# Causal attention rewritten: score stacks in two row halves, V products in rounds over two banks, the mask in the instruction of the maximum

**Trace summary.** One profiled execution on the slowest core, in us unless ns is written; L12 is line 12 of the kernel. 1 busy time (PEld: TensorE's weight loads), 2 busy tenths in 40 slices (PEclk: granted clock), 3 DMA queues, 4 the chain that ended last, 5 costly groups with the idle time before them and its releaser, 6 DMA issues. The chain is left out here.

```text
span 2992.9 us, 57536 instructions
## 1 busy us (share of the span) xinstructions
PE 2648.5 (88%) x17048; PEld 1967.6 (66%) x17048; DVE 1863.1 (62%) x3330; ACT 1468.1 (49%) x2810; POOL 471.2 (16%) x417
## 2 busy tenths in 40 slices
PE   6699999999999999985786488859999999999999
PEld 5555555555555555544674274848899999999988
DVE  5576666666666666636765456454666666666664
ACT  3356666666666666653443111123566666666632
POOL 0100000000000000003766417254000000000062
PEclk9789999999999999997797689679999999999999
DMA  4511111111111111110000200423355555555541
GB/s 158 162 23 23 22 22 22 22 22 22 22 22 22 22 22 22 22 34 29 14 14 7 28 0 0 176 76 113 119 183 184 182 183 183 183 183 183 187 147 60
DMA packets 149179, 233.85 MB, mean 78 GB/s; under 512 B 14278, under 2 KB 94336, under 8 KB 145816
## 3 DMA queue, kind: packets, MB, share of 16 engines
q1 hardware_dynamic: 132264, 205.23, 23.8%
q0 software_dynamic: 6144, 16.79, 1.8%
q10 hardware_dynamic: 10608, 10.23, 1.0%
HBM read 171.32 MB, written 49.81 MB: 74 GB/s over the span
## 5 line engine op out<-in xcount | busy, mean ns | idle before, releaser
L595 DVE TENSOR_REDUCE maxes<-ps_m 128x1 f32<-128x512 f32 (+3 forms) x1280 | 732.6, 601 | 383.9 <-PE ps_m L702 196.7
L659 ACT ACTIVATE probs<-ps_s 128x512 f32<-128x512 f32 (+1 forms) x1280 | 644.5, 549 | 446.9 <-PE ps_s L719 217.0
L719 PE MATMUL ps_s<-q_stack,k_stack 128*128 128x512 f32 (+1 forms) x1280 | 550.2, 433 | 4.9 <-ACT probs L659 4.7
L699 PE MATMUL ps_m<-k_stack,q_stack 96*128 96x512 f32 (+3 forms) x1280 | 513.7, 405 | 25.5 <-DMA k_stack<-q_k_hi 25.1
L719 PEld LDWEIGHTS ps_s<-q_stack,k_stack 128*128 128x128 f32 x1280 | 245.9, 193 | 295.9 <-ACT probs L659 254.6
L735 PE MATMUL ps_o<-probs,v_stack 128*32 128x512 f32 (+1 forms) x2560 | 339.3, 562 | 0.5 <-ACT probs L659 0.5
L148 PE MATMUL ex_ps_y<-moe_dnh,moe_hh 128*128 128x256 f32 x880 | 257.7, 293 | 48.9 <-DVE moe_hl L2023 48.6
L699 PEld LDWEIGHTS ps_m<-k_stack,q_stack 96*128 96x128 f32 x1280 | 253.5, 198 | 49.6 <-issue 25.3
L2139 ACT ACTIVATE moe_silu<-ex_ps_g 128x512 f32<-128x512 f32 (+1 forms) x259 | 137.2, 530 | 296.5 <-PE ex_ps_u L150 179.8
L149 PE MATMUL ex_ps_y<-moe_dnl,moe_hh 128*128 128x256 f32 x880 | 249.3, 283 | 0.0
L150 PE MATMUL ex_ps_y<-moe_dnh,moe_hl 128*128 128x256 f32 x880 | 249.3, 283 | 0.0
(11 more groups left out here) (246 smaller groups left out, 5223.7 us busy)
## 6 DMA issues: line engine op xcount, KB each, us to landing
moe_up<-in_w_up SPq DMA_DIRECT2D x123, 512.0 KB, 5.8
moe_dn<-in_w_down SPq DMA_DIRECT2D x41, 896.0 KB
moe_up<-in_w_up SPq DMA_DIRECT2D x41, 362.0 KB, 4.1
slots_in<-moe_zero SPq DMA_DIRECT2D x39, 256.0 KB, 2.0
moe_rows<-slots_in SPq DMA_DIRECT2D x39, 256.0 KB, 6.5
slots_out<-moe_y ACTq DMA_DIRECT2D x39, 256.0 KB, 4.3
q_k_hi<-qkh SPq DMA_DIRECT2D x8, 1024.0 KB, 4.2
q_k_lo<-qkl SPq DMA_DIRECT2D x8, 1024.0 KB, 6.4
```

The lines of the kernel that those rows point to most:

```text
L595: dve.reduce_max(maxes[:, i, c:c + 1], ps_m[:, (u + x) % 3, 0:w], AX.X).then_inc(max_used, PER_MAX)
L659: act.activation(probs[:, t % (2 * TPC), q0:], ps_s[:, (u + t) % 3, q0:], ACT.Exp, scale=SCALE)\
L699: mm = pe.matmul(ps_m[:, (u + x) % 3, 0:w], q_st[u][0:MROW, i * P:(i + 1) * P], k_st[u][0:MROW, c * CT:c * CT + w], start=True, stop=not d ...
L719: mm = pe.matmul(out[:, q0:], k_st[u][:, kt * P:(kt + 1) * P], q_st[u][:, c * CT + q0:(c + 1) * CT], start=True, stop=diag < 0)
```

**Timings so far.**

- median of 3 runs: 3001.64 us (2997.54 to 3002.05)
- profiled execution: 2995.15 us, span 2992.9 us
- PE / DVE / ACT / POOL busy over the span: 88% / 62% / 49% / 16%
- 160 to 360 us: PE, DVE, ACT busy: 199.46, 134.07, 119.82 us of 200
- 110 to 160 us (before the steady part of attention): PE, DVE busy: 24.79, 28.59 us of 50
- 1160 to 1360 us (attention ends): PE busy: 180.70 us of 200

**Reference program.**

```python
qkv = (x @ qkv_w + qkv_b).reshape(b, s, 3, h, hd)       # b, s, d = 2, 2048, 256; h, hd = 16, 16
q, k, v = (qkv[:, :, 0], qkv[:, :, 1], qkv[:, :, 2])
logits = jnp.einsum('bqhd,bkhd->bhqk', q, k)
logits = jnp.where(causal_mask, -jnp.inf, logits) * scale
att = jax.nn.softmax(logits, axis=-1)
out = jnp.einsum('bhqk,bkhd->bqhd', att, v).reshape(b, s, d)
x = x + (out @ out_w + out_b)
x = x + ffn(layernorm(x)); x = x + ssm(layernorm(x)); x = x + moe(layernorm(x))
```

**Modification.**

- The operand stacks hold q and k twice, in rows 0 to 47 (for the maxima) and in rows 64 to 113 (for the scores that go to ScalarE, with the two rows of the maximum and of ones). Two buffers in place of three; nothing is zeroed. One product of each kind is issued alternately, the second kind 52 pairs later than the first.
- The mask products on TensorE are gone. For the 16 pieces that hold a diagonal VectorE adds a mask of 0 and -1e30 in the instruction that takes the maximum, and writes the sum back to PSUM. Of the 24 other pieces 16 are read in 8 instructions of 1024 columns. In the probabilities GpSimd sets the 128x128 triangle to zero, 16 times per head.
- Tiles with a diagonal are cut to 512, 384, 256, 128 columns (before: 512, 512, 256, 256). V products go in 10 rounds of four tiles of different chunks, accumulated in two banks; two copies per head in place of four, and the sums over column groups in 8 products of 72 columns in place of 16 of 18.
- One turn of the maxima per head in place of four; it and the sums use banks of `ps_m`. Two DMAs of the maximum rows per head in place of eight, and twelve loads of stacks in place of six.
- All 32 heads are written out, without a loop.

```diff
-TILES_OF = [(c, kt, 0 if kt < c * TPC + 2 else CT // 2) for c in range(4) for kt in range((c + 1) * TPC)]
-MAXES = [(i, c, min(CT, (i + 1) * P - c * CT)) for i in range(SEQ // P) for c in range(i // TPC + 1)]
...
+SLOT_TILES = [[(3, kt) for kt in range(6, 16)],
+              [(2, kt) for kt in range(2, 12)],
+              [(2, 0), (2, 1)] + [(1, kt) for kt in range(8)],
+              [(3, kt) for kt in range(6)] + [(0, kt) for kt in range(4)]]
+NROUND = 10
+IN_B = {2: 2, 3: 6}
...
+def score_tile(s):
+
+    c, kt = SLOT_TILES[s % TPC][s // TPC]
+    return c, kt, max(kt - c * TPC, 0) * P
...
+MAX_COLS = [(i, i // TPC, i % TPC + 1) for w in (2, 1, 0, 3) for i in range(w, SEQ // P, TPC)]
+MAX_PIECES = ([(i, c, w * P) for i, c, w in MAX_COLS]
+          + [piece for a, b in zip(((12, 2), (13, 2), (14, 2), (15, 2), (4, 0), (5, 0), (6, 0), (7, 0)),
+                                   (12, 13, 14, 15, 8, 9, 10, 11))
+             for piece in ((a[0], a[1], CT), (b, 0, 2 * CT))])
+NP = len(MAX_PIECES)
+TURN_BEFORE, FIN_BEFORE = 3, 21
...
+CHUNK_AFTER, LOW_AFTER, NORMAL_AFTER = 0, 3, 20
+LAG = NT + 12
...
@@ sync @@
+                for n in range(1, HEADS + 1):
+                    if n + 1 < HEADS:
+                        sp.wait_ge(max_ps, n * NP + START)
+                        load_stacks(sp, n + 1, 0, a_in[(n + 1) % 2])
+                    sp.wait_ge(m_lo, n + START)
+                    for r, part in ((MROW, mh), (MROW + 1, ml)):
+                        sp.dma_start(q_st[(n - 1) % 2][ROWS + r:ROWS + r + 1, :].bitcast(F32)
+                                     .rearrange("o (t p) -> o t p", p=P), part[:, :].bitcast(F32)).then_inc(mrow_in, 16)
+                    if 2 <= n < HEADS:
+                        sp.wait_ge(s_ps, (n - 1) * NT + START)
+                        load_stacks(sp, n, ROWS, b_in[n % 2])
...
@@ gpsimd @@
+                            pool.affine_select(diag, diag, [[1, P]], ALU.is_ge, zero, base=0, channel_multiplier=-1)\
+                                .then_inc(p_causal, 1)
...
@@ vector @@
-                for st in (q_st[0], k_st[0], q_st[1], k_st[1], q_st[2], k_st[2]):
-                    dve.tensor_copy(st[:, :].rearrange("p (c t) -> p c t", t=CT),
-                                    zeros[:, :].rearrange("p (o t) -> p o t", o=1).broadcast_to([P, SEQ // CT, CT]))\
-                       .then_inc(zeroed, 1)
...
+                def maximum(n, x):
+                    i, c, w = MAX_PIECES[x]
+                    bank = RING_AT[x] % BANKS
+                    dve.wait_ge(max_ps, n * NP + x + 1 + START)
+                    if x < len(MAX_COLS):
+                        dve.tensor_tensor_reduce(out=ps_m[:, bank, 0:w], in0=ps_m[:, bank, 0:w],
+                                                 in1=g.const[:, C_QK + CT - w:C_QK + CT], scale=1.0, scalar=-3e38,
+                                                 op0=ALU.add, op1=ALU.max, accum_out=maxes[:, n % 2, i, c:c + 1])\
+                           .then_inc(ring_free, 1)
+                        return
+                    whole = ps_m[:, bank, 0:w] if w <= CT else ps_m[:, bank:bank + 2, :].rearrange("p a b -> p (a b)")
+                    dve.reduce_max(maxes[:, n % 2, i, c:c + 1], whole, AX.X).then_inc(ring_free, 1)
...
@@ tensor @@
+                    mm = pe.matmul(ps_m[:, ring % BANKS, 0:w], q_st[n % 2][0:STACK, i * P:(i + 1) * P],
+                                   k_st[n % 2][0:STACK, c * CT:c * CT + w], start=True, stop=True)
...
-                    mm = pe.matmul(out[:, q0:], k_st[u][:, kt * P:(kt + 1) * P], q_st[u][:, c * CT + q0:(c + 1) * CT],
-                                   start=True, stop=diag < 0)
-                    if diag >= 0:
-                        w = P * (1 + diag % 2)
-                        mm = pe.matmul(out[:, q0:q0 + w], g.ident_bf[:, :], g.mask_bf[:, 3 * P - w:3 * P],
-                                       start=False, stop=True)
...
+                    pe.matmul(ps_s[:, t % BANKS, q0:], k_st[n % 2][ROWS:ROWS + HEIGHT, kt * P:(kt + 1) * P],
+                              q_st[n % 2][ROWS:ROWS + HEIGHT, c * CT + q0:(c + 1) * CT], start=True, stop=True)\
+                      .then_inc(s_ps, 1)
...
+                def times_v(n, r):
+                    if r == 0:
+                        pe.wait_ge(v_in, n + 1 + START)
+                        if n:
+                            pe.wait_ge(o_copied, n * 2 + START)
+                    pe.wait_ge(p_ready, n * NT + (r + 1) * TPC + START)
+                    if r >= 6:
+                        pe.wait_ge(p_causal, n * 4 * TPC + (r - 5) * TPC + START)
+                    for col in range(TPC):
+                        c, kt, q0 = score_tile(r * TPC + col)
+                        bank = 1 if r < IN_B.get(col, 0) else 0
+                        begins = r == 0 or r == IN_B.get(col, 0)
+                        ends = r == NROUND - 1 or r + 1 == IN_B.get(col, 0)
+                        mm = pe.matmul(ps_o[32 * col:32 * col + 32, bank, q0:], v_st[n % 3][:, kt, :],
+                                       probs[:, (n * NT + r * TPC + col) % (2 * TPC), q0:],
+                                       start=begins, stop=ends, tile_position=(0, 32 * col))
                     mm.then_inc(pv_done, 1)
...
+                def pair(k, n=None, x=None, part=0):
+
+                    t = k - LAG
+                    ready_products(t)
                     if n is not None:
...
+                        scores_for_max(n, x, part)
+                    if 0 <= t < HEADS * NT:
+                        if t % NT == 0:
+                            pe.wait_ge(mrow_in, (t // NT + 1) * 32 + START)
+                            pe.wait_ge(b_in[t // NT % 2], (t // NT // 2 + 1) * LOADS + START)
+                        scores(t // NT, t % NT)
```

More of the change, by code:

```diff
@@ L28 @@
 C_IDENT = 0
-C_MASK_QK = 128
-C_MASK_KQ = 256
-C_SEL = 512
+C_SEL = 128
 SELW = 18
[L33 to L42, removed]
+C_NEG_TAU = 272
+C_TAU_MASK = 276
+C_STEP = 308
+C_SAME_S = 340
+C_SAME_G = 356
+C_UPPER = 364
+C_LEFT = 492
+C_LIMITS = 500
+C_TILE = 516
+C_QK = 556
+C_END = C_QK + 4 * P
 def host_constants():
@@ L49, in host_constants @@
     c[:, C_IDENT:C_IDENT + P] = np.eye(P)
-    c[:, C_MASK_QK:C_MASK_QK + P] = np.where(i[None, :] > i[:, None], MASKED, 0)
-    c[:, C_MASK_KQ:C_MASK_KQ + P] = MASKED
-    c[:, C_MASK_KQ + P:C_MASK_KQ + 2 * P] = np.where(i[:, None] > i[None, :], MASKED, 0)
+    c[:, C_QK + 3 * P:C_QK + 4 * P] = np.where(i[None, :] > i[:, None], MASKED, 0)
     for j in range(HD + 1):
-        c[i % 32 == j, C_SEL + j] = 1
+        for col, (bank_a, bank_b) in enumerate(((3, None), (2, None), (1, 2), (0, 3))):
+            c[32 * col + j, C_SEL + bank_a * SELW + j] = 1
+            if bank_b is not None:
+                c[32 * col + j, C_SEL + (4 + bank_b) * SELW + j] = 1
     tau, s = i // NSTATE, i % NSTATE
@@ L419, in _ @@
                 in_pairs(pe, step)
-TILES_OF = [(c, kt, 0 if kt < c * TPC + 2 else CT // 2) for c in range(4) for kt in range((c + 1) * TPC)]
-MAXES = [(i, c, min(CT, (i + 1) * P - c * CT)) for i in range(SEQ // P) for c in range(i // TPC + 1)]
[L427 to L440, removed]
+SLOT_TILES = [[(3, kt) for kt in range(6, 16)],
[4 more added lines that the diff above has]
+IN_B = {2: 2, 3: 6}
+NT = 4 * NROUND
+def score_tile(s):
[8 more added lines that the diff above has]
+TURN_BEFORE, FIN_BEFORE = 3, 21
+RING_AT, TURN_RING, FIN_RING = [], None, None
+for x in range(NP):
+    taken = sum((w + CT - 1) // CT for _, _, w in MAX_PIECES[:x]) + (x >= TURN_BEFORE) + (x >= FIN_BEFORE)
+    RING_AT.append(taken)
+TURN_RING = RING_AT[TURN_BEFORE] - 1
+FIN_RING = RING_AT[FIN_BEFORE] - 1
+PER_RING = 42
+BANKS = 3
+assert RING_AT[-1] + 2 == PER_RING and PER_RING % BANKS == 0
+assert all(RING_AT[x] % BANKS < 2 for x in range(NP) if MAX_PIECES[x][2] > CT)
+CHUNK_AFTER, LOW_AFTER, NORMAL_AFTER = 0, 3, 20
+LAG = NT + 12
 HEADS = BATCH * H
 STACK = 3 * HD
-MROW = 96
+MROW = STACK
+HEIGHT = STACK + 2
+ROWS = 64
 SCALE = HD ** -0.5
@@ L448, in batch_head, with ring_freed @@
     return n // H, n % H
+def ring_freed(n, ring):
+    n, ring = n + ring // PER_RING, ring % PER_RING
+    whole = n * NP + min(max(n - 2, 0), HEADS)
+    if ring == FIN_RING:
+        return whole + (NORMAL_AFTER + 1) * (n < HEADS) + 1 if n >= 2 else 0
+    if ring == TURN_RING or not 0 <= n < HEADS:
+        return 0
+    x = max(y for y in range(NP) if RING_AT[y] <= ring)
+    return whole + x + 1 + (n >= 2 and x > NORMAL_AFTER)
 def phase_attention(nc, top, g):
@@ L460, in phase_attention @@
         sem = Semaphores(nc, ctx, g.used)
-        q_st = [sb(f"q_stack{u}", [P, SEQ], FR) for u in range(3)]
-        k_st = [sb(f"k_stack{u}", [P, SEQ], FR) for u in range(3)]
+        q_st = [sb(f"q_stack{u}", [P, SEQ], FR) for u in range(2)]
+        k_st = [sb(f"k_stack{u}", [P, SEQ], FR) for u in range(2)]
         v_st = [sb(f"v_stack{u}", [P, SEQ // P, 32]) for u in range(3)]
         probs = sb("probs", [P, 2 * TPC, CT])
```

(235 more changed lines are left out.)

112 lines of the change are left out of this document (34 added, 78 removed).

**Forecast.** The prediction took VectorE as the new bound, at 24 to 25 us per head, and expected 29 with stalls: 32 x (36.5 - 29) = 240 us plus some 15 at the start, 3001.6 - 255, about 2745 us, range 2660 to 2850.

**After the run.** The kernel now needs 3.9% more time.

The kernel takes 3115.19 us after the change (3110.02 to 3129.57), 1.0387 of the time before (95% interval 1.037 to 1.0404): slower by 3.9%.

What follows compares the result with a forecast made beforehand.

Steps and rivals of the forecast that it cites:

- TensorE sets the pace, busy 199.60 of 200 us at full clock: Attention before the change: TensorE bounds the time, with VectorE busy 132 and ScalarE 123 of 200 us.
- the new TensorE work: TensorE per head after the change: 21 to 27 us, or 30 us if nothing overlaps, so VectorE comes first.
- The overlap of row halves: Score products in different row halves: if they overlap, a pair costs 0.24 to 0.38 us instead of 0.48.
- VectorE's work: VectorE per head after the change: wide, 512-column, masked and small instructions, 24 to 25 us together.
- The wide read: VectorE reads of 1024 columns: eight per head, 9.7 us, at 1.04 ns a column and 148 ns an instruction.
- The masked maximum: VectorE's sixteen masked reads per head: 7.7 us, perhaps 9 with their second operand and write.
- The allowance of 4 us per head for stalls: Three engines near 25 us, coupled by three-bank rings and in-order V rounds: 4 us added, 29 us per head expected.
- The row of maxima behind the stack loads: Each head in attention: its late arrival is one of the stalls within the added 4 us.
- The 15 us at the start: Start of the kernel: some 15 us saved because no stack is zeroed.
- The strongest other side: Attention: doubled masked maximum, no overlap, GpSimd's triangles and maximum rows holding TensorE; 38 us per head, 3050 us; slower given 0.04.

**Why the prediction was wrong.**

The main cause: the change cut the score products from 96 and 128 rows of the array, most of them zero, to 48 and 50 rows, and in attention the granted TensorE clock fell from 1.00 to 0.70 (760 to 960 us). A head went from 36.7 to 39.8 us in the steady part, and the kernel from 3001.85 to 3115.19 us. With zero rows added to the changed kernel, so that each half has 64, and nothing else done, the clock there was 0.94, a head took 33.8 us and the kernel 2944.87 us. The plainest pair of runs has no side-by-side products: with 48 and 50 rows 3614.7 us at a clock of 0.51, with 96 and 128 rows 2972.1 us at 1.00, the same products in the same order.

The low clock is not all of it. The forecast was 2745 us, 370 us below what was measured. The zero rows gave back 170 us of this, and with them the kernel was faster than before, but still above the forecast range of 2660 to 2850 us. Splitting the reads of 1024 columns gave back 92 us more. The last 108 us, down to the forecast, were not taken apart.

Point by point:

- "TensorE sets the pace, busy 199.60 of 200 us at full clock": right. The step that failed comes after it. The prediction put the new TensorE work at 21 to 27 us per head, or 30 with no overlap, from durations that were taken at full clock, and took the clock along unasked. Measured, TensorE is busy for 33.3 us per head (167.45 of 200 us, heads of 39.8). With the zero rows it is 26.1 us, and with 96 and 128 rows and no halves 30.5 us at full clock, so the sum itself was good. At 1.2 GHz a round of V products takes 1.94 us instead of 1.06 and the sums of a head 3.66 instead of 1.98, all on an engine that works in program order and that the others wait for. The zero rows of the old stacks looked like waste; they came with a full clock.
- The overlap of row halves was forecast and is there: both products of a pair start within 0.01 us in 93% of the pairs. The Trainium skill, in "TensorE: Matmul & The Clock Gate", section "Why this matters for your kernels", says that products with small K (few rows of the array) in distinct row groups run concurrently; the trace agrees. What the overlap is worth depends on the clock. With 48 and 50 rows the kernel with halves took 3115.19 us and the one without 3614.7 us, 500 us apart. With zero rows, at full clock or nearly so, it was 2944.87 and 2972.1 us, 27 us apart. There the overlap saves 4.4 us of TensorE's work per head and 1.1 us of the head; in both kernels TensorE and VectorE wait for each other (busy 155 and 140 of 200 us with halves, 175 and 134 without). That these waits are why so little is left was not tested.
- VectorE's work was put at 24 to 25 us per head. The groups of the two maximum lines sum to 789 us, 24.7 us per head; all of VectorE is busy for 118.51 of 200 us, 23.6 us per head, since these groups overlap in part. The wide read was put at 1213 ns and took 1224. The masked maximum costs more than a plain one (713 ns and 141 ns for reading the accumulator at 512 columns, against 683), but with the mask left out of the maximum the kernel still took 3110.42 us. In the changed kernel it isn't on the path.
- The allowance of 4 us per head for stalls was too small even with the clock back: 33.8 us is 9 above the 25 us of VectorE. Splitting the reads of 1024 columns, which hold two of three banks until they end, brought 33.8 to 30.9 us and 2944.87 to 2853.25 us. The trace of the changed kernel shows the pattern: a wide read starts at 822.63 us and takes 1.22 us, a read of 512 columns follows it, TensorE fills one bank at 823.91 us, runs a V round of 1.06 us, and fills the second bank only at 825.33 us, and VectorE starts its next wide read at 825.86 us after 1.42 us idle. The rest, some 6 us, was not taken apart.
- The row of maxima behind the stack loads, named as a stall, is small in the changed kernel: in 400 to 1200 us TensorE's weight loads waited 8.9 us for it and its products 4.8. With zero rows the loads waited 21.4 us in that stretch, and with zero rows and split reads 39.8 us, so this stall grows as the rest of the head shrinks.
- The 15 us at the start did not come. The first head is normalised at 225.5 us, before the change at 215.8; its stacks are no longer zeroed, but 24 loads of 128 KB for the first two heads replace 12. Zeroing four stacks again moved the first head by 7 us. Whether the loads cost what the zeroing saved was not tested.
- The strongest other side was put at 3050 us, through a masked maximum of twice the cost, halves that do not overlap, and GpSimd's triangles holding TensorE. The time did end on that side, by none of them; TensorE's V products waited 0.8 us for GpSimd in all. No rival had the clock in it.

My first explanation of the result fell as well: that waits for VectorE let the clock drop. The Trainium skill's advice in the section named above is to keep TensorE busy so that it keeps its clock. The run without halves and with 48 and 50 rows disagrees: 195 of 200 us busy at 0.51. The advice was not enough here. Nor do the runs show which property of the few-row products matters; they show only that adding rows of zeros to them changed the granted clock.

**What to carry to other kernels.**

When a change makes matmuls read fewer rows, compute its gain at both clock levels, and read the granted clock first when the result is off. Rows of zeros, written once at the start, can be worth having (7 us of zeroing here against 170 us gained): keep stacks padded until a run shows that the clock holds without. A read that spans two banks of a three-bank ring saves one instruction's fixed cost and can lose more than that while TensorE, in its program order, refills the banks: here eight such reads per head saved 8 x 0.15 us and, taken apart, gave 2.9 us back.

**What the runs showed of the hardware.**

- Products of 48 and 50 rows, one after the other, TensorE 94 to 98% busy: granted 0.50 to 0.51 over all of 160 to 1360 us. The same with 96 and 128 rows, the added rows all zero: 1.00 in 360 to 1160 us.
- Products of 48 and 50 rows side by side: 0.68 to 0.75 in the stretches of 200 us from 160 to 1360 us, between 0.50 and 1.00 inside the head. With 64 and 64 rows: 0.91 to 0.94 in 360 to 1160 us. With 48 and 50 rows and a product of 128 rows before each pair: 0.89 to 1.00.
- An fp32 product of 128 columns with 64 output rows, put between such pairs, took 0.56 us of TensorE's time at full clock.
- The add-and-maximum on VectorE is followed by an accumulator read of 141 ns.
